# Self-attention scores contracted over 128 rows, and a second, rotated value product

### What does this kernel compute?

```python
def _L0_attn_ref(x, Wq, Wk, Wv, Wo):
    ...
    q = (x @ Wq).reshape(B, N, NUM_HEADS, HEAD_DIM).transpose(0, 2, 1, 3)
    k = (x @ Wk).reshape(B, N, NUM_KV_HEADS, HEAD_DIM).transpose(0, 2, 1, 3)
    v = (x @ Wv).reshape(B, N, NUM_KV_HEADS, HEAD_DIM).transpose(0, 2, 1, 3)
    k = jnp.repeat(k, g, axis=1)
    v = jnp.repeat(v, g, axis=1)
    attn = jnp.einsum('bhqd,bhkd->bhqk', q, k) * SCALE
    causal = jnp.triu(jnp.ones((N, N), dtype=bool), k=1)
    attn = jnp.where(causal, -jnp.inf, attn)
    attn = jax.nn.softmax(attn, axis=-1)
    out = jnp.einsum('bhqk,bhkd->bhqd', attn, v)
    out = out.transpose(0, 2, 1, 3).reshape(B, N, DIM)
    return out @ Wo
```

### Which lines change?

The scores of one batch were made by 16 matmuls per tile, each over 64 of the 128 rows (two key heads), 64 queries by 128 columns. Now there are 8, each over all 128 rows (four key heads), 64 queries by 256 columns. The order of the heads in the scores changes with it, and the rows of the output weight are permuted on the host to match. The turned x gets 64 more columns, a copy of its first 64, by a second copy on ScalarE; the value product is made twice, from the tile as it is and from the tile rotated by 64 tokens, so that each copy of values on ScalarE reads and writes the same partitions. Before, half of these copies moved data from one half of the partitions to the other.

```diff
@@ -1639,7 +1639,7 @@
         t1 = sb("t1", [P, 2, D])
         st, mv, rs, rlog, rseed, rtmp = (g.ln[name] for name in ("st", "mv", "rs", "rlog", "rseed", "rtmp"))
         xn = g.kc[:, 0:2]
-        xT = sb("sa_xT", [P, 2, KD, P])
+        xT = sb("sa_xT", [P, 2, KD, P + SQ])
         qT = sb("sa_qT", [P, 2, GROUPS, P])
         kT = sb("sa_kT", [P, 2, 2, KV, SQ])
         vv = sb("sa_v", [P, 2, 2, KV, 2, VW])
@@ -1704,7 +1704,8 @@
                     act.wait_ge(s["trx"], done(i, u))
                     act.wait_ge(s["vp"], before(i, u))
                     bank = psum[:, TR, :].rearrange("p (k t) -> p k t", k=KD)
-                    nc.scalar.copy(xT[:, u], bank).then_inc(s["xe"], 1)
+                    nc.scalar.copy(xT[:, u, :, 0:P], bank)
+                    nc.scalar.copy(xT[:, u, :, P:P + SQ], bank[:, :, 0:SQ]).then_inc(s["xe"], 1)
 
                 def qv_evac(i, u):
                     act.wait_ge(s["qp"], done(i, u))
@@ -1713,11 +1714,11 @@
                     act.wait_ge(s["vp"], done(i, u))
                     act.wait_ge(s["pv"], before(i, u))
 
-                    bank = psum[:, OP, 0:P].rearrange("p (v d) -> p v d", v=KV)
+                    bank = psum[:, OP, 0:2 * P].rearrange("p (r v d) -> p r v d", r=2, v=KV)
                     for b in range(2):
                         rows = slice(b * SQ, (b + 1) * SQ)
-                        for j in range(2):
-                            last = nc.scalar.copy(vv[rows, u, j, :, b, 0:HD], bank[j * SQ:(j + 1) * SQ])
+                        for r in range(2):
+                            last = nc.scalar.copy(vv[rows, u, b ^ r, :, b, 0:HD], bank[rows, r])
                     last.then_inc(s["ve"], 1)
 
                 def exps(i, u):
@@ -1951,7 +1952,9 @@
                     else:
                         pe.wait_ge(s["tp"], done(i, 1))
                         pe.wait_ge(s["x2"], last_one(i - 1, 1))
-                    product(pe, psum[:, OP, 0:P], xT[:, u], wv[:]).then_inc(s["vp"], 1)
+                    for r in range(2):
+                        last = product(pe, psum[:, OP, r * P:(r + 1) * P], xT[:, u, :, r * SQ:r * SQ + P], wv[:])
+                    last.then_inc(s["vp"], 1)
 
                 def scores(i, u):
                     pe.wait_ge(s["qe"], done(i, u))
@@ -1960,11 +1963,8 @@
                     for n in range(GROUPS):
                         for j in range(2):
                             rows = slice(j * SQ, (j + 1) * SQ)
-                            for half in range(2):
-                                dims, heads = slice(half * 2 * HD, (half + 1) * 2 * HD), slice(half * 2, half * 2 + 2)
-                                out = psum[rows, SB + half, :].rearrange("p (v n t) -> p v n t", v=2, n=GROUPS)[:, :, n, :]
-                                last = pe.matmul(out, qT[dims, u, n, rows], kT[dims, u, j, heads],
-                                                 start=True, stop=True)
+                            out = psum[rows, SB + n // 2, :].rearrange("p (v b t) -> p v b t", v=KV, b=2)[:, :, n % 2, :]
+                            last = pe.matmul(out, qT[:, u, n, rows], kT[:, u, j], start=True, stop=True)
                     last.then_inc(s["sp"], 1)
 
                 def turn_probs(i, u):
@@ -1993,7 +1993,7 @@
                         for j in range(2):
                             rows = slice(j * SQ, (j + 1) * SQ)
                             last = pe.matmul(psum[rows, PB + p // 4, (p % 4) * 2 * VW:(p % 4 + 1) * 2 * VW], pT[:, u, p, rows],
-                                             vv[:, u, j, p // 2].rearrange("p b n -> p (b n)"), start=True, stop=True)
+                                             vv[:, u, j, p % 4].rearrange("p b n -> p (b n)"), start=True, stop=True)
                     last.then_inc(s["pv"], 1)
 
                 def turn_out(i, u):
@@ -2490,7 +2490,7 @@
 
         "sa_wq": a["L0_attn_Wq"].reshape(D, KV, 4, HD).swapaxes(1, 2).reshape(D, D),
         "sa_wk": a["L0_attn_Wk"], "sa_wv": a["L0_attn_Wv"],
-        "sa_wo": a["L0_attn_Wo"],
+        "sa_wo": a["L0_attn_Wo"].reshape(KV, 2, 2, HD, D).transpose(1, 0, 2, 3, 4).reshape(D, D),
         "wr": a["L0_ffn_w_gate_router"].T,
         "experts": np.concatenate([gate_up, wd[:, 0:P]], 2),
         "wd_rest": np.concatenate([wd[:E_ // 2, P:F], wd[E_ // 2:, P:F]], 1).swapaxes(0, 1),
```

### Where does the old version spend its time?

The page is one execution under the profiler, slowest core; times in us unless marked ns, Lnnn a source line. Parts: engine busy times, 40 slices in busy tenths (PEclk is TensorE's granted clock), DMA queues, the critical chain, the costliest instruction groups (busy, mean ns, idle before and its releaser), DMA issues. The chain is left out here.

```text
span 1498.2 us, 41525 instructions
## 1 busy us (share of the span) xinstructions
PE 1408.8 (94%) x15730; PEld 1179.3 (79%) x15730; DVE 869.4 (58%) x1982; ACT 777.7 (52%) x1559; POOL 523.9 (35%) x560
## 2 busy tenths in 40 slices
PE   6799999999999999999999999999999899966796
PEld 3378888888888888888888888888888777745685
DVE  7756555655655555655555555655555256665765
ACT  2346555555565565555555555655555333335553
POOL 3333333333333333333333333333333001123787
PEclk9999999999999999999999999999999999977999
DMA  6042010210210120111102100201110100017686
GB/s 251 22 154 77 30 30 16 91 30 16 67 54 17 30 91 16 31 37 70 31 21 71 44 25 21 91 16 31 47 43 2 61 1 30 30 56 224 170 168 124
DMA packets 38937, 91.22 MB, mean 61 GB/s; under 512 B 8136, under 2 KB 11723, under 8 KB 37259
## 3 DMA queue, kind: packets, MB, share of 16 engines
q1 hardware_dynamic: 31904, 72.38, 14.7%
q0 software_dynamic: 6432, 16.32, 4.8%
q10 hardware_dynamic: 434, 0.08, 0.0%
HBM read 71.93 MB, written 36.01 MB: 72 GB/s over the span
## 5 line engine op out<-in xcount | busy, mean ns | idle before, releaser
L1088 POOL TENSOR_TENSOR ksq<-kc 128x512 f32<-128x512 f32 x200 | 208.4, 1042 | 422.7 <-DVE kc L1133 420.8
L1133 DVE TENSOR_TENSOR kc<-psum,bk_sb 128x512 f32<-128x512 f32 x200 | 138.3, 692 | 235.2 <-PE psum L107 234.6
L990 ACT COPY v_sb<-psum 128x512 f32<-128x512 f32 x192 | 112.7, 587 | 277.2 <-PE psum L107 277.2
L1004 ACT ACTIVATE probs<-psum 128x1024 f32<-128x1024 f32 x208 | 201.0, 1023 | 75.4 <-PE psum L1279 75.3
L1081 POOL TENSOR_TENSOR y_lo<-y_sb,y_hi 128x256 fp32r<-128x256 f32 x190 | 139.8, 736 | 231.3 <-ACT y_hi L963 231.3
L1279 PE MATMUL psum<-qbd,k 64*128 64x128 f32 x3328 | 211.9, 278 | 0.1
L1296 PEld LDWEIGHTS psum<-v_sb,probs 128*64 128x64 f32 x6144 | 186.9, 138 | 18.2 <-issue 18.2
L1139 DVE TENSOR_REDUCE kss<-ksq 128x16 f32<-128x512 f32 x200 | 136.5, 682 | 111.4 <-POOL ksq L1088 111.4
L1296 PE MATMUL psum<-v_sb,probs 128*64 128x33 f32 x6144 | 197.6, 224 | 0.0
L1279 PEld LDWEIGHTS psum<-qbd,k 64*128 64x128 f32 x3328 | 193.3, 188 | 4.5 <-ACT k L976 0.3
L107 PE MATMUL psum<-wk_hi,y_hi 128*128 128x512 f32 x400 | 177.0, 442 | 11.0 <-issue 8.9
(11 more groups left out here) (264 smaller groups left out, 2006.4 us busy)
## 6 DMA issues: line engine op xcount, KB each, us to landing
y_sb<-in_y SPq DMA_DIRECT2D x48, 512.0 KB, 3.6
slots_dram<-in_blank SPq DMA_DIRECT2D x9, 2080.0 KB
expert_raw<-in_experts SPq DMA_DIRECT2D x8, 1024.0 KB, 6.0
x_sb<-slots_dram SPq DMA_DIRECT2D x23, 260.0 KB, 2.9
x_sb<-in_x SPq DMA_DIRECT2D x1, 1536.0 KB, 10.5
wq<-in_wq SPq DMA_DIRECT2D x4, 256.0 KB, 5.4
xa_wo<-in_wo SPq DMA_DIRECT2D x1, 1024.0 KB, 12.1
y_tail<-in_y_tail SPq DMA_DIRECT2D x8, 128.0 KB, 21.6
```

The lines of the kernel that those rows point to most:

```text
L1004: nc.scalar.activation(probs[:, buf(u), :], psum[:, bank:bank + 2, :].rearrange("p a n -> p (a n)"), ACT.Exp, scale=SCALE).then_inc(s["ex" ...
L1088: nc.gpsimd.tensor_tensor(sq[:, buf(n)], kc[:, buf(n)], kc[:, buf(n)], ALU.mult).then_inc(s["ksq"], 1)
L1133: nc.vector.tensor_tensor(kc[:, buf(n)], psum[:, K_BANK, :], g.bk[:], ALU.add).then_inc(s["kb"], 1)
```

### How fast was the old version?

| what | value |
|---|---|
| median of 3 runs | 1501.77 us (1500.01 to 1502.02) |
| the profiled execution, its own time | 1500.01 us |
| its span in the trace | 1498.2 us |
| TensorE (PE) busy | 1408.8 us, 94% |
| VectorE (DVE) busy | 869.4 us, 58% |
| ScalarE (ACT) busy | 777.7 us, 52% |
| granted TensorE clock, mean | 0.975 |

### Faster or slower?

Slower: a run takes 0.97% more time than it did.

| | before | changed |
|---|---|---|
| median | 1501.77 us | 1515.6 us |
| the profiled execution, its own time | 1500.01 us | 1519.61 us |
| its span | 1498.2 us | 1517.7 us |

The ratio is 1.0097, with a 95% interval of 1.0081 to 1.0114: some 14.5 us slower (0.0097 x 1501.8), 12.2 to 17.1 by the interval. It isn't the quotient of the two medians (1.0092): these are over nine executions each, and the record holds 37 of the changed kernel.

A forecast was written before the change was run, and what follows sets the result against it. TensorE was taken to set the pace of the self-attention stage; 7.1 us for the value products and 5.2 us for the scores, together 12.4 us on 1501.8, gave 1514.2 us, range 1508 to 1519.

The forecast's parts named there:

- TensorE paces the stage, so its added time moves the end: Self-attention middle rounds: TensorE busy 36.50 of 37.50 and 35.99 of 37.00 us, so its changes move the end nearly one to one.
- The value products cost 7.1 us: Value product per pair tile, four matmuls to eight: a second copy costs another 0.89 us, eight times, all on the path.
- The scores get slower although they have half the instructions: Scores per pair tile: only two array pieces work at once instead of four, 1.78 us by twos, 0.75 us more.
- Only the second score group of the last round is hidden: Last round: TensorE's 2.04 us wait for the exponentials covers its second score group, leaving 7 x 0.75 = 5.2 us.
- The added copy of x costs nothing: ScalarE's added copy of 256 columns: an estimated 0.35 us, while ScalarE waits for TensorE.
- The way to no loss, a flat price per record: Split-array records cost about 33 ns whatever their columns, saving 4 us; idle TensorE absorbs value products: 1498 us; chance faster 0.02.

The follow-up runs named there:

- The value part alone: The kernel before with the second value product, the rotated copy of x and the straight value copies, scores as before: ratio 1.0049 (1.0032 to 1.0066).
- the scores alone: The changed kernel with one value product, no rotated copy of x and the old value copies; scores over 128 rows stay: ratio 1.0019 (0.9999 to 1.0040).
- the lower 64 rows only: The changed kernel with each score matmul over the lower 64 rows only, products of two key heads left out: 1525.37 us in one execution.

### Why was the prediction right?

**The cause.** The kernel became some 14 us slower, and its self-attention stage 12.0 us longer, because TensorE, which was busy 97% of that stage's middle rounds, got more work in series there: eight more value products of 0.9 us each, and scores that can use only two pieces of the array at a time where they used four (1.87 instead of 1.03 us for each of eight groups). The stage, which runs in four rounds, grew from 142.3 to 154.3 us. In a middle round the value products added 1.78 us when they were put in alone, the new scores 1.66 us when they were put in alone, and both together 3.45 us.

**TensorE paces the stage, so its added time moves the end: right.** In the middle rounds of the changed kernel TensorE is again busy 40.35 of 41.34 us, and the growth of 3.45 us is the growth of its two groups of instructions (1.80 + 1.68 us) to 0.03 us.

**The value products cost 7.1 us: right.** Each went from 0.89 to 1.79 us from its start to the next group. The value part alone made the kernel slower by a factor of 1.0049 (1.0032 to 1.0066), 7.4 us, and its stage grew by 8.5 us, about 0.9 of it by a lower clock at its start. That the value copies on ScalarE no longer cross partitions gave nothing back. One copy took 263 ns before and 262 ns after, and four of them 1.09 and 0.86 us, but TensorE had waited for them only once, some 0.2 us behind the first score group. With the value part alone this wait was gone, but the turns (transposes) of the probabilities started 6.05 us after that group, as before, since they wait for the softmax.

**The scores get slower although they have half the instructions: right, and shown.** The prediction read from the spacing of the trace's records, two for each matmul (32 ns apiece for the scores, 111 ns on the whole array, 128 columns each), that four 64x64 pieces of the array work at once, and that matmuls over all 128 rows leave only two. Two kernels with identical instruction shapes settle it (both leave out half of the score products, so only their times count): with matmuls of 64 rows that all use the lower half of the rows the group took 1.87 us, with the halves in alternation 1.03 us. The length of the sum (64 or 128 rows) had no effect: 1.87 us both times, two pieces at work. The Trainium skill has this count of pieces in "TensorEngine Tiling (Array Packing)", sections "Available Configurations" and "Key Properties": 128 rows by 64 columns makes two tiles, 64 by 64 four, and different tiles can load weights and multiply in parallel. The trace agrees with that rule: an estimated 3.55 us of streaming for 8 matmuls of 256 columns (16 records of 222 ns, twice the 111 ns that a record of 128 columns takes on the whole array) came down to 1.87 us with two tiles and 1.03 us with four. Only the term's size was a little off, 0.84 us a group instead of 0.75: the forecast set the bare streaming time of the new group (1.78 us) against the measured time of the old one (1.03 us), and the new one too took some 0.1 us more than its streaming time.

**Only the second score group of the last round is hidden: right for that round, but the first round hides some too.** The prediction let this one group hide behind the softmax and put the scores at 5.2 us. With the scores alone the stage grew by 4.6 us: 1.66 us in each middle round, but only 0.94 us in the first and 0.37 us in the last, where two full groups would give 1.68 us. In the last round TensorE's wait for the exponentials shrank from 2.04 to 1.17 us, just one group's growth. The other group's 0.84 us stayed, but the work behind the wait took 9.13 instead of 9.58 us, at a mean granted clock of 1.00 instead of 0.74, and no term stood for that. In the first round two waits shrank: the one for the exponentials from 1.07 to 0.65 us, and some 0.2 us between the first group and the next (1.24 us from start to start before, where the group itself takes 1.03 us):

```profile
1197.41 1.10 PE L1966 MATMUL psum<-sa_kT,sa_qT 64*64 64x128 f32 x32
1198.65 1.98 PE L1919 MATMUL psum<-xa_wo,ctxT 128*128 128x512 f32 x4
...
1207.11 1.09 PE L88 MATMUL psum<-ident_sb,sa_p 128*128 128x128 f32 x8 [1.07 <-ACT sa_p L1726]
```

Sizing seven groups 0.09 us too small put the forecast 0.6 us too low; the overlooked waiting (0.6 us) and the clock (0.45 us) put it too high. That 5.2 came so near 4.6 us is partly luck.

**The added copy of x costs nothing: nearly.** It took 0.38 us (0.35 was estimated). In the middle of the stage it is hidden, but at the start of the stage TensorE waited 0.38 us for it, and the way to the first query product grew from 2.73 to 3.01 us.

**The way to no loss, a flat price per record: refuted.** With records of 256 columns the spacing was 117 ns by twos and 64 ns by fours (1.87 and 1.03 us over 16), while those of 128 columns took 32 ns by fours: the price goes with the columns and the number of pieces at work. Nor did the idle time of TensorE take up the value products: in the middle rounds it stayed at 1.0 us, since it lies behind waits for the exponentials that move along with the scores.

**The sum.** 12.4 us were forecast and the stage grew by 12.0 us in the profiled executions. The difference of the medians is 13.8 us, and the ratio gives 12.2 to 17.1 us. The runs don't tell where the rest comes from: the stage was measured in one execution of each kernel, outside it no instruction differs, and the clock ahead of it varies from execution to execution. The two parts tried alone gave 7.4 and 2.9 us by their ratios (the second between 0 and 6), which add up to 10.3 us. So the mechanism is shown by the rounds of the traces, and the whole times fit it only within their noise.

### What carries over to other kernels?

When a matmul uses 64 rows and 64 columns of the array, count the pieces that work at once before merging it into a larger one: a block-diagonal sum over 128 rows halves the instructions but also the pieces at work, and costs nearly twice the array time for the same result (1.87 against 1.03 us here). Read that from the trace as the spacing of the records against the spacing of full-array records with as many columns, and keep neighbouring matmuls on different pieces: the order alone moved a group of 16 matmuls from 1.03 to 1.52 us. Work that is added to the pacing engine to straighten another engine's copies must be paid for by those copies on that path; here a group of them went from 1.09 to 0.86 us and the stage got no shorter, since the pacing engine hardly waited for them.

### What did the runs show of the hardware?

- Blocks of matmuls on different pieces of the array overlap where one follows the other. Four long matmuls on one piece and then four on the other took 2.79 us, not the estimated 3.55 us of strict succession, and the records in flight in 0.2 us rose from one to five around the change of piece and fell to two behind it.
- ScalarE's copies of values (64 partitions by 128 elements) took 263 and 262 ns each, but four took 1.09 us before and 0.86 us in the changed kernel. Before, their starts lay about 0.28 us apart; now the two copies on the same partitions start 0.16 us apart and overlap. No run separates the straight partitions from the new order of the copies. The first line is from the kernel before:

```profile
1227.78 1.09 ACT L1720 COPY sa_v<-psum 64x128 f32<-64x128 f32 x4 [1.20 <-PE psum L96]
```

```profile
1237.61 0.86 ACT L1721 COPY sa_v<-psum 64x128 f32<-64x128 f32 x4 [2.09 <-PE psum L96]
```

- The granted clock in the last round differed between kernels. After the exponentials' wait of 2.04 us it was 0.61 in the kernel before and the first turns of the probabilities took 1.97 us; with the wait at 1.17 us in the changed kernel it stayed at 1.00 and they took 1.09 us. The two levels are 1.2 and 2.4 GHz, and 0.61 is a mix of them. In the other kernels too it was low (0.56 to 0.60) behind waits of 1.52 to 2.04 us and 1.00 behind 1.17 and 0.24 us. But with the lower 64 rows only, whose groups are as long as the changed kernel's, it fell already in the second score group, ahead of any wait, and was 0.64 behind it, so the shorter wait isn't shown to be the cause.

```profile
1315.60:1322.00 6.40, 5.93 (x63) 5.21 (x65) 5.05 (x19) 3.50 (x7) 0.00 (x0) 0.61 0.00 0
```

```profile
1334.00:1340.00 6.00, 3.82 (x64) 3.27 (x66) 5.09 (x19) 3.44 (x7) 0.00 (x0) 1.00 0.01 3
```

```profile
1338.00:1345.00 7.00, 5.68 (x55) 4.40 (x53) 5.88 (x19) 3.68 (x6) 0.00 (x0) 0.64 0.00 0
```

These are windows on the last round of the kernel before, of the changed kernel, and of the kernel with the lower 64 rows only.
